# Moving the transposes of the probabilities in the second cross-attention, and giving them two banks

## What was changed

On TensorE the transposes of a block come between the next block's scores and the preceding block's weighted sum, in every round and not only in the last one. Their output goes to PSUM bank 2 for even and bank 6 for odd blocks. The signal `rows_free`, which lets SyncE load the next block into the ring, moves from the first transpose of block c to the first tile of the weighted sum of block c. On ScalarE the copy of the turned probabilities of block c comes in front of the exponential of block c + 1.

```diff
@@ def sums(c)
         for t in range(tiles(c)):
             i = pe.matmul(m.bank(3 + c % 2)[:, 0:W], m.prT[c % 2][:, t * P:(t + 1) * P], m.ctx_one[c % RING][:, t, :],
                           start=(t == 0), stop=(t == tiles(c) - 1))
+            if t == 0 and c >= 1:
+                i.then_inc(s["rows_free"], 1)
         i.then_inc(s["x1_out_full"], 1)
 
     def turn_probabilities(c):
         pe.wait_ge(s["x1_pr_ready"], c + 1)
         for t in range(tiles(c)):
-            i = pe.transpose(m.bank(6 if c == N_FULL else 2)[:, t * P:(t + 1) * P], m.pr[c % 2][:, t * P:(t + 1) * P], m.ident[:, :])
-            if t == 0 and c >= 1:
-                i.then_inc(s["rows_free"], 1)
+            i = pe.transpose(m.bank(2 + c % 2 * 4)[:, t * P:(t + 1) * P], m.pr[c % 2][:, t * P:(t + 1) * P], m.ident[:, :])
         i.then_inc(s["x1_prT_full"], 1)
...
     for c in range(N_FULL + 1):
         if c + 1 <= N_FULL:
             score(c + 1)
-        if c == N_FULL:
-            turn_probabilities(c)
+        turn_probabilities(c)
         if c >= 1:
             sums(c - 1)
         if c == N_FULL:
             pe.wait_ge(s["x1_last_ready"], 1)
             pe.matmul(m.bank(5)[:, 0:P], m.small[:, 1:2].to_broadcast([P, P]), m.ident[:, :],
                       start=True, stop=True).then_inc(s["x1_last_full"], 1)
-        else:
-            turn_probabilities(c)
     sums(N_FULL)
...
     def keep_turned(c):
         cols = slice(0, tiles(c) * P)
         act.wait_ge(s["x1_prT_full"], c + 1)
-        act.copy(m.prT[c % 2][:, cols], m.bank(6 if c == N_FULL else 2)[:, cols]).then_inc(s["x1_prT_kept"], 1)
+        act.copy(m.prT[c % 2][:, cols], m.bank(2 + c % 2 * 4)[:, cols]).then_inc(s["x1_prT_kept"], 1)
...
     for c in range(N_FULL + 1):
         if c + PARTS <= N_FULL:
             high(c + PARTS)
+        keep_turned(c)
         if c + 1 <= N_FULL:
             probabilities(c + 1)
-        keep_turned(c)
```

## The program it belongs to

```python
Sim = (encoder_hc @ w1)[:, :, None] + (decoder_hq @ w2)[:, None, :] + jnp.einsum('bid,bjd->bij', encoder_hc * w3, decoder_hq) + b_sim[0]
A = jax.nn.softmax(Sim, axis=2)
hq_hat = jnp.einsum('bij,bjd->bid', A, decoder_hq)
Batt = jax.nn.softmax(jnp.max(Sim, axis=2), axis=1)
...
hcq = feats @ W_qv + b_qv
```

## Baseline

| what | value |
|---|---|
| time, median of 3 runs | 945.88 us |
| the profiled execution: its time, its span | 944.94 us, 943.1 us |
| TensorE busy, share of the span | 922.2 us, 98% |
| granted TensorE clock, mean | 0.998 |
| weighted sums of this stage (line 1180), first to last start | 702.3 to 792.0 us |
| 735 to 750 us: TensorE, VectorE, ScalarE, GpSimd busy | 15.00, 8.71, 9.47, 5.07 us |
| 735 to 750 us: share of the DMA engines busy | 0.91 |
| one block, first transpose to the next block's (749.51 to 753.29 us) | 3.78 us |
| in it, first score product to first product of the weighted sum (749.87 to 751.45 us) | 1.58 us |

### Profiler output for the unedited kernel

How to read it: one execution, slowest core, us unless ns; L and a number is a source line. 1 busy time by engine, 2 the same in 40 slices (tenths; PEclk the granted TensorE clock), 3 DMA queues, 4 the chain that set the end, 5 groups by cost and what they waited for, 6 DMA issues and landing times.

```text
span 943.1 us, 30896 instructions
## 1 busy us (share of the span) xinstructions
PE 922.2 (98%) x13383; PEld 732.1 (78%) x13383; DVE 704.2 (75%) x1072; ACT 571.7 (61%) x1408; POOL 373.0 (40%) x406
## 2 busy tenths in 40 slices
PE   6999999999999999999999999989989999999998
PEld 5677777777777777777777777788977778899998
DVE  4688888888998888888888888865045554468887
ACT  5666666667666666677666666614156663356664
POOL 2644444444444444444444444300123331413432
PEclk9999999999999999999999999999999999999999
DMA  6011111100111011100100100049758998409992
GB/s 240 25 25 26 26 25 25 26 25 25 26 25 26 25 25 26 25 26 25 26 25 26 25 3 4 3 143 396 250 210 270 278 277 300 149 3 333 323 326 94
DMA packets 78556, 98.11 MB, mean 104 GB/s; under 512 B 21585, under 2 KB 56929, under 8 KB 78433
## 3 DMA queue, kind: packets, MB, share of 16 engines
q1 hardware_dynamic: 77344, 94.67, 31.1%
q10 hardware_dynamic: 1088, 1.57, 0.5%
HBM read 95.68 MB, written 0.13 MB: 102 GB/s over the span
## 4 chain that ended last, share of the span: by engine, by line
PE 94%; DVE 3%; ACT 1%; DMA 1%; issue 0%; SPq 0%; DVEq 0%
PE ps L375 29%; PE ps L426 18%; PE ps L436 9%; PE ps L384 7%; PE ps L1611 6%; PE ps L1180 5%; PE ps L1079 3%; PE ps L1628 2%; PE ps L1632 2%; PE ps L1629 2%; PE ps L292 1%; PE ps L1169 1%; PE ps L1171 1%; PE ps L1170 1%; PE ps L1187 1%; DVE probsT L708 1%
## 5 line engine op out<-in xcount | busy, mean ns | idle before, releaser
L688 DVE TENSOR_REDUCE x_peak<-ps 128x1 f32<-128x512 f32 (+1 forms) x400 | 250.5, 674 | 71.5 <-PE ps L426 70.2
L603 ACT ACTIVATE probs<-ps,x_peak 128x512 f32<-128x512 f32 (+1 forms) x400 | 265.0, 714 | 35.3 <-DVE x_peak L688 35.3
L708 DVE STREAM_TRANSPOSE probsT<-probs 128x1024 f32<-128x1024 f32 (+1 forms) x200 | 225.4, 1182 | 1.8 <-ACT probs L603 1.6
L426 PE MATMUL ps<-keys,qT 64*32 64x512 f32 (+1 forms) x3200 | 219.8, 583 | 0.8 <-ACT keys L590 0.6
L590 ACT COPY keys<-ps 128x512 f32<-128x512 f32 (+1 forms) x200 | 118.0, 591 | 158.4 <-PE ps L375 158.3
L436 PEld LDWEIGHTS ps<-probsT,vals 64*32 64x32 f32 x6016 | 120.8, 106 | 86.0 <-issue 81.7
L877 POOL TENSOR_SCALAR vals<-vals_t,x_side 128x512 f32<-128x512 f32 (+1 forms) x100 | 152.1, 1539 | 51.8 <-PEq L444 51.8
L375 PE MATMUL ps<-ctxT_hi,wk_hi 128*128 128x512 f32 (+1 forms) x400 | 157.3, 393 | 0.0
L375 PE MATMUL ps<-ctxT_hi,wk_lo 128*128 128x512 f32 (+1 forms) x400 | 154.2, 386 | 0.0
L375 PE MATMUL ps<-ctxT_lo,wk_hi 128*128 128x512 f32 (+1 forms) x400 | 154.0, 385 | 0.0
L436 PE MATMUL ps<-probsT,vals 64*32 64x128 f32 x6016 | 133.8, 270 | 0.0
(11 more groups left out here) (259 smaller groups left out, 1312.8 us busy)
## 6 DMA issues: line engine op xcount, KB each, us to landing
m_w<-in_m_w SPq DMA_DIRECT2D x32, 1024.0 KB, 7.7
ctx_raw<-in_ctxT SPq DMA_DIRECT2D x24, 512.0 KB, 3.7
ctx_two<-in_ctxT SPq DMA_DIRECT2D x24, 512.0 KB, 4.0
ctx_one<-in_ctx SPq DMA_DIRECT2D x24, 512.0 KB, 5.1
x_shrinkT<-x_shrink SPq DMA_DIRECT2D x384, 1.0 KB, 1.7
f_h1T<-in_f_h1T SPq DMA_DIRECT2D x1, 4096.0 KB, 18.0
f_h2T<-in_f_h2T SPq DMA_DIRECT2D x1, 4096.0 KB, 27.8
m_shared_w<-in_m_sw SPq DMA_DIRECT2D x2, 1024.0 KB, 8.3
```

What stands on the lines that cost most here:

```text
L426: i = pe.matmul(m.ps[32 * j:32 * (j + 1), score_bank(t) + odd, 0:nt * P], m.qT[rows, 4 * group + j, qs], m.keys[rows, 4 * group + j, 0:nt ...
L603: return act.activation(m.probs[t][:, odd, 0:nt * P], m.ps[:, score_bank(t) + odd, 0:nt * P], ACT.Exp, bias=m.peak[slot][:, 1, 2 * (t // H ...
L688: dv.tensor_reduce(m.peak[slot][:, 1, 2 * (t // HALF) + odd, t % HALF:t % HALF + 1], m.ps[:, score_bank(t) + odd, 0:nt * P], AX.X, ALU.min ...
L708: i = dv.transpose(m.probsT[:, cs, 0:4 * nt, t % HALF * 32:t % HALF * 32 + 32], m.probs[t][:, :, 0:nt * P].rearrange("p c (b k) -> p c b k ...
```

## Timing with the edit

The kernel now needs 0.9% more time.

The kernel with the change takes 956.28 us (median of 5 runs, 952.5 to 957.22), against 945.88 us before (945.57 to 947.4). The ratio estimated from the runs is 1.009, with a 95% interval of 1.0075 to 1.0105; the two medians alone give 1.011.

The account below looks back on a forecast made before the run. It took a two-block loop through the ctx_two load as the bound, 4.1 to 4.25 us per block against 3.78: about 19 blocks give plus 6.2 to 9 us, less 0.3 and 0.9, so 952.3 us, range 947 to 956.

Parts of the forecast that it names:

- a loop over two blocks through the load: Ring-buffer release to next release through the ctx_two load: 4.1 to 4.25 us per block against 3.78 us, ScalarE waiting for DMA.
- The loop's length: Landing, high part to exponential, transposes, first tile and issue: together 8.2 to 8.5 us for two blocks.
- one round and a half: How much later in the order of work the buffer-freeing signal would come, leaving two rounds instead of three.
- the landing: Time for a ctx_two load to land, taken as 3.7 to 4.0 us within the loop.
- The start and the end of the stage: Savings at the stage's two ends: 0.3 us at the start and 0.9 us at the end taken off.
- What the change was to bring: Copy wait gone from TensorE's round: 0.12 us per block, some 2.5 us over 21 blocks; TensorE's own block 3.66 us.
- The other way it named: Loads land sooner when less crowded, or the loop has more slack: about 942.5 us; chance of faster 0.13.
- The low part in the loop: VectorE's low part stands before its maximum, within the 3.23 us from high part's start to exponential's end.

## Review

### Why the prediction was right, and which term was too small

The prediction said slower, 952.3 us with a range of 947 to 956. The measured median of 956.28 us lies 0.28 us above that range; the ratio from the runs, 1.009 (1.0075 to 1.0105) times 945.88 us, lies inside it, at 953.0 to 955.8 us. Its mechanism, a loop over two blocks through the load, was the one that the runs show; the sizes of some terms were off. Point by point:

- **The main cause.** The change moved the signal that frees a ring buffer from the first transpose of a block to the first tile of that block's weighted sum, which now comes in the following round. The load of block c + 5 then has only two rounds until the work on it must be done, since ScalarE's rounding and VectorE's low part of that block stand in front of the maximum and the exponential of block c + 3. This closes a loop of 8.49 us for two blocks through the DMA. The number that shows it: with the signal put at the next block's first score product, and nothing else changed, the kernel took 940.98 us instead of 956.28 us; with only the signal moved in the kernel before, it took 958.36 us instead of 945.69 us.
- **The loop's length.** It was added up as 8.2 to 8.5 us from the starts in the timeline: 4.5 us of work and 3.7 to 4.0 us of landing. Along the chain of waits, in usual turns, it measured 8.49 us with a landing of 4.05 us and 8.36 us with one of 3.92 us, so 4.44 us of work. Right. In the order of work the release comes one round, one group of transposes and one tile behind the first transpose, not "one round and a half"; the sum did not use this.
- **The mis-sized term: the landing.** The prediction took 3.7 to 4.0 us, from the median and range of five loads in 20 us, and so 4.1 to 4.25 us per block, 6.2 to 9 us in all. Measured were 4.36 us per block (78.4 us for 18 steps), and 9.5 us in all against the same 18 steps before. The chain of the kernel after passes through eight landings in this stage, of 4.00, 6.53, 4.01, 5.40, 4.05, 3.92, 4.88 and 4.14 us, 4.62 us on average. While the load had slack, a landing of 4.5 us, the slowest in the kernel before, cost nothing; once it is on the path, each late one is paid in full: behind the landing of 6.53 us a turn of the loop took 10.95 us, behind that of 5.40 us 9.85 us, behind that of 4.88 us 9.32 us. What makes single loads land late was not tried.
- **The start and the end of the stage.** The prediction took off 1.2 us there. In the profiled executions the stage grew by 9.9 us, 0.4 us more than the 18 steps, so nothing came off. These 1.6 us and 1.9 us more in the steps than the middle of 6.2 to 9 us are what the 6.4 us of the forecast lacked inside the stage; another 1.8 us of the profiled difference is the scatter ahead of it.
- **What the change was to bring.** The prediction held that without the wait for the copy 0.12 us of each block would go and TensorE's own block would be 3.66 us. The sum rightly left this out, since TensorE does not set the pace while the loop does. The term itself was too small. With the new order kept and the signal put early, the kernel was 4.7 us faster than the one before (940.98 against 945.69 us), and its undisturbed block took 3.56 us. That is also what the old order takes without the wait, as the one such block near the end of the stage of the kernel before shows (timeline of TensorE):

```profile
781.69 2.01 PE L1180 MATMUL ps<-ctx_one,x_prT 128*128 128x257 f32 x8
783.54 0.60 PE L1187 MATMUL ps<-ident,x_pr 128*128 128x128 f32 x4
...
785.35 1.90 PE L1180 MATMUL ps<-ctx_one,x_prT 128*128 128x257 f32 x8
787.09 1.03 PE L1187 MATMUL ps<-ident,x_pr 128*128 128x128 f32 x8
```

Its transposes start at 783.54 and 787.09 us, 3.55 us apart. The wait costs 0.12 us ahead of the weighted sum, which the prediction counted, and 0.11 us more inside it, which it did not: from the first product to the next transposes 1.85 us behind a wait (781.69 us) and 1.74 us without one (785.35 us). 3.78 less 3.56 us over some 21 blocks is an estimate of 4.6 us, and 4.7 us were measured.

- **The other way it named.** The kernel would take about 942.5 us if the loads landed sooner when less crowded, or if the loop had more slack. Neither was so: with the DMA engines busy 0.79 of 735 to 750 us instead of 0.91, the median landing stayed at 4.0 us, and with the second load of each block left out (its rows then being old ones) it fell only to 3.6 us.
- **A rival that it did not name.** TensorE might have stood because the new order asks for the probabilities earlier. That was excluded: with the same order and the early signal TensorE's block was 3.56 us, and in the old order the late signal alone cost 12.7 us.
- **The low part in the loop.** The loop counted VectorE's low part, which stands ahead of the maximum. With the maximum put first and the signal still late, the kernel took 943.02 us, and the mean block fell from 4.36 to 3.74 us. A loop shorter by some 1.1 us explains 0.55 us of these 0.62 us; the rest may be fewer late landings (the slowest was 4.8 us), which was not isolated.

### What to carry to other kernels

When an instruction is moved, see which signals travel with it or are left behind. A signal that frees a buffer belongs on the earliest instruction that stands behind the last reader, also when that instruction has nothing to do with the buffer. To price a later release, follow the loop from release through issue, landing and every in-order queue to the next release, and divide by the number of rounds that it spans; if that exceeds the busiest engine's round, the difference is paid in every round. Take the landing with its slow cases and not at its median, because slack hides them until it is gone; and look for work in front of the critical instruction in some idle engine's queue, where a swap of order can shorten the loop.

### What the runs showed that was not expected

- The usual landing of a 512 KB load hardly depends on a second one of the same size issued 0.4 us behind it: 4.0 us with it, 3.6 us with the second load left out (medians of 740 to 760 us).
- The latest landings come behind a slow issue. Five times in the six profiled executions SyncE's issue of `ctx_one` took 0.96 to 1.94 us instead of 0.47 us (one more took 0.60 us), two of them in the kernel after (1.10 us at 716.91 us and 1.20 us at 739.96 us). Each time the load of `ctx_two` issued next was the slowest of its execution, or the second slowest: 6.53 and 5.40 us in the kernel after, 5.9 us with the signal put early, 5.2 us with the late signal in the old order, and 4.7 us with the second loads left out. One more load was late, with 5.6 us (the early signal again, 733.58 us), and it was under way when the slow issue of that execution began (737.55 us). All others landed within 4.9 us. What delays both is open.
- The order of the 18 matmuls of a block costs nothing by itself, 3.55 us in the old and 3.56 us in the new order where TensorE does not wait, but it moves time between the groups. From the first product of the weighted sum to the next group it is 1.74 us where transposes follow (785.35 to 787.09 us, kernel before) and 1.55 us where scores follow (754.00 to 755.55 us, with the signal put early); for the transposes it is 0.35 against 0.43 us, and for the scores 1.46 against 1.58 us. Why is open.
- Executions of one kernel differ by several microseconds whatever limits them: the 25 runs of the kernel before span 942.81 to 948.33 us, the five after the change 952.5 to 957.22 us.
